# Joining the maxima of the next pair's first head ahead of the projection's low half

## The diff under test

In VectorE's `second_head(n)`, the call `join_maxima(n + 1, 0)` now stands behind `roots(7)`, ahead of `project_lo(n + 2, 0)` and `top_steps(n, 1, 0)`. Nothing else is changed; all other engines' programs are as before.

```diff
                     if more:
                         max_piece(n + 1, 0, 5)
                     roots(7)
+                    if more:
+                        join_maxima(n + 1, 0)
                     if ahead:
                         project_lo(n + 2, 0)
                     top_steps(n, 1, 0)
-                    if more:
-                        join_maxima(n + 1, 0)
                     roots(8)
                     if n > 0:
                         outputs_lo(n - 1, 1)
```

## What the kernel has to compute

```python
h = concatenate([layernorm_tokens(patchify(x) @ W), txt], axis=1)      # (4, 768, 256)
xn = rmsnorm(layernorm(h))
q, k, v = xn @ Wq, xn @ Wk, xn @ Wv                                    # 16 heads of 64
sim = where(causal_mask, -max, q @ k.T * 64 ** -0.5)
attn = softmax(sim, axis=-1)
h = h + (sigmoid(xn @ Wg) * (attn @ v)) @ Wout
...
top_p, top_idx = top_k(softmax(layernorm(h) @ gate_w).T, 192)
h = h + scatter_add(gelu(rows(top_idx) @ w1) @ w2 * top_p)
```

## Where the time went without the edit

| what | value |
|---|---|
| time, median of 3 runs | 1137.53 us (1131.24 to 1146.47) |
| the profiled execution: its own time | 1141.61 us |
| the profiled execution: its span | 1139.8 us |
| mean granted clock of TensorE | 0.979 |
| PE busy | 1050.6 us (92%) |
| DVE busy | 820.1 us (72%) |
| ACT busy | 708.1 us (62%) |
| POOL busy | 651.2 us (57%) |
| chain that ended last | PE 62%, DVE 19%, ACT 6%, DMA 5%, issue 5%, POOL 2% |

### Its profile

One profiled execution on the slowest core, in us unless ns is written; L12 is line 12 of the kernel. 1 busy time (PEld: TensorE's weight loads), 2 busy tenths in 40 slices (PEclk: granted clock), 3 DMA queues, 4 the chain that ended last, 5 costly groups with the idle time before them and its releaser, 6 DMA issues.

```text
span 1139.8 us, 27262 instructions
## 1 busy us (share of the span) xinstructions
PE 1050.6 (92%) x10314; PEld 897.5 (79%) x10315; DVE 820.1 (72%) x2353; ACT 708.1 (62%) x1628; POOL 651.2 (57%) x662
## 2 busy tenths in 40 slices
PE   7888998999999899999899998998889999799996
PEld 3667876788787688878678776776689999799996
DVE  5567678667858867776878898888575898366651
ACT  2376665676655667656566765567756867386862
POOL 0386655666645556755556664556916786544433
PEclk9899999999999999999999999999999999899998
DMA  5252221223432112433111232214235755665552
GB/s 169 71 122 60 72 53 41 67 53 64 106 88 52 43 47 55 90 89 89 43 46 44 51 75 66 74 47 120 68 103 150 199 168 125 170 166 161 145 139 28
DMA packets 86061, 103.08 MB, mean 90 GB/s; under 512 B 19930, under 2 KB 79194, under 8 KB 85930
## 3 DMA queue, kind: packets, MB, share of 16 engines
q1 hardware_dynamic: 68830, 81.82, 26.5%
q0 software_dynamic: 9488, 13.64, 6.4%
q10 hardware_dynamic: 7612, 5.88, 2.3%
HBM read 50.67 MB, written 12.73 MB: 56 GB/s over the span
## 4 chain that ended last, share of the span: by engine, by line
PE 62%; DVE 19%; ACT 6%; DMA 5%; issue 5%; POOL 2%; SPq 1%; ACTq 0%; DVEq 0%; POOLq 0%
PE pj_b L818 28%; PE mx_b L818 5%; PE st_b L818 4%; DVE mx_b L1637 4%; PE mx_b L848 4%; PE st_b L866 4%; PE st_b L870 4%; PE o_b L891 3%; PE o_b L895 3%; PE o_b L893 3%; DVE mx L1640 2%; PE tr_b L906 1%; POOL p_lo L728 1%; DVE mx L1646 1%; PE st_b L869 1%
## 5 line engine op out<-in xcount | busy, mean ns | idle before, releaser
L728 POOL TENSOR_TENSOR p_lo<-p,p_hi 128x512 f16<-128x512 f32 (+1 forms) x384 | 396.5, 1045 | 308.5 <-ACT p_hi L1332 306.4
L1331 ACT ACTIVATE p<-st_b 128x512 f32<-128x512 f32 (+1 forms) x384 | 207.7, 541 | 134.4 <-PE o_b L895 69.1
L1332 ACT ACTIVATE p_hi<-st_b 128x512 f16<-128x512 f32 (+1 forms) x384 | 208.6, 543 | 0.0
L1637 DVE CUSTOM_DVE_ANT_0 mx_b<-mx_b,mask_q 128x128 f32<-128x128 f32 (+3 forms) x384 | 163.8, 466 | 12.1 <-PE mx_b L848 11.9
L870 PE MATMUL st_b<-query_max,key_max 65*128 65x512 f16 (+3 forms) x512 | 158.0, 309 | 0.0
L866 PE MATMUL st_b<-query_both,key_both 128*128 128x512 f16 (+3 forms) x512 | 148.7, 310 | 4.7 <-ACT p_hi L1332 2.7
L891 PE MATMUL o_b<-v_hi,p_hi 128*128 128x65 f16 x1344 | 140.2, 195 | 8.2 <-DVE heads_out L1662 4.6
L848 PE MATMUL mx_b<-key_both,query_both 128*128 128x512 f16 (+3 forms) x512 | 126.5, 312 | 20.1 <-DVE mx L1637 11.0
L891 PEld LDWEIGHTS o_b<-v_hi,p_hi 128*128 128x128 f16 x1344 | 123.4, 98 | 23.4 <-DVE heads_out L1662 12.3
L893 PE MATMUL o_b<-v_lo,p_hi 128*128 128x64 f16 x1344 | 139.2, 193 | 0.0
L895 PE MATMUL o_b<-v_hi,p_lo 128*128 128x65 f16 x1344 | 139.1, 194 | 0.0
(11 more groups left out here) (217 smaller groups left out, 2968.3 us busy)
## 6 DMA issues: line engine op xcount, KB each, us to landing
w_raw<-in_L_ffn_w SPq DMA_DIRECT2D x60, 512.0 KB, 5.4
query_both<-cut_q_hi SPq DMA_DIRECT2D x128, 96.0 KB, 2.2
key_both<-cut_k_hi SPq DMA_DIRECT2D x64, 96.0 KB, 2.2
key_both<-cut_k_lo SPq DMA_DIRECT2D x64, 96.0 KB, 2.2
query_max<-cut_q_lo SPq DMA_DIRECT2D x64, 96.0 KB, 2.2
key_max<-cut_k_hi SPq DMA_DIRECT2D x64, 96.0 KB, 2.2
ffn_rows<-xn SPq DMA_DIRECT2D x4, 768.0 KB, 4.5
w_raw<-in_L_ffn_w ACTq DMA_DIRECT2D x4, 512.0 KB, 4.5
```

What stands on the lines that cost most here:

```text
L728: pool.tensor_tensor(p_lo[:, hd, at:at + w], p32[:, e % RING32, 0:w], p_hi[:, hd, at:at + w], ALU.subtract).then_inc(p_lo_done, 1)
L1331: act.activation(p32[:, e % RING32, 0:w], st_b[:, i % 2, 0:w], ACT.Exp, scale=SCALE)
L1332: act.activation(p_hi[:, hd, at:at + w], st_b[:, i % 2, 0:w], ACT.Exp, scale=SCALE).then_inc(st_free, 1)
L1637: r = dve.tensor_tensor_reduce(scores, scores, mask_q[:, 512 - w:512], 1.0, MASKED, ALU.add, ALU.max, mx[:, hd, col:col + 1])
```

## Forecast, written ahead of the run

The prediction took TensorE to bound the stage of the pairs, busy for 92% of the span. From 1137.5 us it added 1.7 us for later low halves and subtracted 0.5 us given back: 1138.7 us, between 1131 and 1146.

## On the chip

New time over old: 1.0055, so slower.

| what | before | after |
|---|---|---|
| time, median of 20 runs each | 1142.88 us | 1148.06 us (1143.79 to 1154.05) |
| ratio | | 1.0055, 95% interval 1.004 to 1.007 |
| the profiled execution: its own time | 1141.61 us | 1147.91 us |
| the profiled execution: its span | 1139.8 us | 1146.1 us |
| mean granted clock | 0.979 | 0.977 |

The change makes the kernel slower by about 6.3 us (0.0055 x 1142.88), well inside 2% but clear of noise. The means of the 20 runs lie 6.2 us apart (1142.15 and 1148.38), the medians 5.2. In a second session the same kernel measured 1.0060 (1.0040 to 1.0081).

A forecast was written before the change was run, and what follows sets the result against it.

The forecast's parts named there:

- The gate: Ahead of turning the maxima: TensorE also waits for aT_lo, 4.8 us in 4 times, so an earlier join alone gains nothing.
- the 8.6 us of waits that looked like a prize: TensorE's turning of the maxima waits for the join, 8.6 us in 15 times; little of it can be had.
- The delay between the read of the accumulator and the join: On VectorE, a join straight behind the read starts 0.17 us after it; low halves come later, at most 5.1 us in 30 pairs.
- a third of the delay, 1.7 us: Share of the low halves' delay, at most 5.1 us in 30 pairs, that was counted on the path.
- the projection has another bank to fill: Reason given, beside ACT often being VectorE's next wait, for counting only a third of the delay, 1.7 us.
- Sum: 1137.5 + 1.7 - 0.5 = 1138.7 us: Whole kernel: start 1137.5 us, plus 1.7 us of delay on the path, minus 0.5 us given back in nine pairs.
- The prediction's way to slower: Moved join meets GpSimd's subtraction in all 30 pairs: 24 us, 1161.8 us; slower by over 2% given 0.02.
- The 0.5 us given back in the nine pairs with steps of the choice: In nine pairs the join passes ahead of the steps of the choice, perhaps giving back 0.5 us.
- The start of the sum: The time of the kernel before, taken as 1137.5 us, to which the forecast's terms were added.
- The stated range: Time of the changed kernel between 1131 and 1146 us; within 2% given 0.97.

## Afterwards

### Why the prediction was wrong

The main cause of the measured 1.0055: the moved join makes VectorE's later instructions late, up to the second low half of the turned outputs, and TensorE waits for that half ahead of turning the maxima. TensorE's waits at that place rose from 14.7 to 20.4 us in the traces, beside a growth of the time by about 6.3 us; 5.0 us of this rise are the same in a second trace of the changed kernel. 3.07 us of it lie in three of 31 pairs (4, 12 and 20), where the delay of some 0.2 us puts a small VectorE instruction, the ninth step of the token roots, behind the start of a GpSimd subtraction, whose end it then waits for. (The low half is the part of a factor that VectorE writes; turning the maxima is TensorE's transposition of the six columns of row maxima.)

- The gate was named rightly: that an earlier join lets the turning start no earlier, as TensorE also waits for the second low half of the turned outputs, which VectorE writes behind it in either order. Of the 8.6 us of waits that looked like a prize, 0.42 us stood at a moved join, in pair 0, which has no such half to wait for; it was gained. In pair 23 of the changed kernel the join was done at 632.69 us and the turning started at 634.24, 0.09 us behind the end of that half. With the join moved ahead of the steps of the choice but behind the projection's low half, the ratio to before was 1.0016 (0.9993 to 1.0038) and the idle time of pairs 22 to 28 stayed as it was.
- The delay between the read of the accumulator and the join was sized rightly, 0.17 us a pair. The low halves behind it came a little later than that, in pair 23 the projection's by 0.25 us and the turned outputs' by 0.20. That a third of the delay, 1.7 us, was counted on the path came close by luck: twelve pairs show together 1.9 us more idle time, but the reason given, that the projection has another bank to fill, was beside the point, as the path goes over the turned outputs.
- The step that failed: "Sum: 1137.5 + 1.7 - 0.5 = 1138.7 us". For the change it has +1.2 us; about 5 us by the medians and 6 by the ratio were measured. It counted the delay as a plain shift and left out what the shift collides with. In pairs 4, 12 and 20 the ninth root step took 1.06 us instead of 0.15 and ended with GpSimd's subtraction; TensorE's idle time there went from 0.35 to 1.38 us, +3.07 us in three pairs. With the join moved in these three pairs alone the ratio to before was 1.0036 (1.0011 to 1.0062); with it moved in all the others, 1.0012 (0.9986 to 1.0037). With the subtraction beside it replaced by a write of zeros in these pairs, the root step took 0.15 us and the kernel was 3.6 us faster than the changed one beside it by the medians, though the intervals of the two ratios (1.0017 to 1.0053 and 1.0040 to 1.0081) overlap.
- The prediction's way to slower had the right mechanism at the wrong instruction. It asked whether the moved join, of two SBUF operands, would meet GpSimd's subtraction in 30 pairs, at 24 us. At its new place the join took clearly longer only in pair 9 (1.15 us, before 0.36) and in pair 1 (4.21 us, before 3.70); in the three pairs that cost most, the subtraction met the root step behind it. What a move delays has to be held against the other engines' timelines, and not the moved instruction alone.
- The 0.5 us given back in the nine pairs with steps of the choice did not come. Of these, pairs 22 to 28 lost 0.17 to 0.18 us each. The half that holds TensorE stands behind the steps in both orders, so passing them gave nothing, as the prediction's own argument on the gate had it.
- The start of the sum failed too, and by more: 1137.5 us was a median of three executions between 1131 and 1146, and twenty gave 1142.88 us. Of the 9.4 us between the forecast and the measured 1148.06 us, 5.4 come from this start. With the same terms on the right start the sum would have been 1142.9 + 1.2 = 1144.1, still 4 us short. The stated range was no wider than the spread of those three executions, with no room above it for a slower kernel.

The Trainium skill, "SBUF — State Buffer", section "Who interferes with whom", says that a VectorE instruction with two SBUF inputs contends with a GpSimd instruction that reads SBUF but not with one that only writes it. The traces agree: the root step took 1.06 us beside the subtraction and 0.15 us beside the write of zeros. The Trainium skill, "SBUF — State Buffer", section "SBUF: two separate sides", says that of two such instructions the one that starts first gets the shared pair of ports for its whole length. The traces agree here too: started 0.11 us behind the subtraction, the root step ended with it. The low half of the turned outputs, with one operand in PSUM, took its usual 0.55 us beside a running subtraction.

What stays open: with the second low half straight behind the moved join the turning's waits fell to 11.8 us, 2.9 below before, and yet the kernel measured 1.0034 (1.0009 to 1.006); a lower granted clock (0.9773 against 0.9787) accounts for about half of that by an estimate from the executions of before. About 1 us of the 6.3 is also not located: 5.0 us of added waits stand in both traces of the changed kernel. The gate explains where the changed kernel waits more; it doesn't explain why that order isn't faster. Nor do the times alone confirm the collision's share: with the root step put behind that half, the idle time in the three pairs fell to 0.4 us and the kernel measured 1.0014, but one beside it that kept the collision (a different GpSimd piece was replaced) measured 1.0018.

### What to carry to other kernels

Before moving an instruction forward, find the last of the waits that hold the consumer: where another producer stood behind it on the same engine in both orders, the move gave nothing and cost 0.17 to 0.18 us in pairs 22 to 28. An instruction that needs the result just written is better off with one independent instruction in between: straight behind the read of the accumulator the join started 0.17 us after it and held back what followed, while behind a low half of 0.55 us its wait was met. And a shift of a tenth of a microsecond isn't always worth a tenth: look at which short instructions behind it have two SBUF operands, and whether a GpSimd instruction starts near them.

### What the runs showed of the hardware

A VectorE instruction on 128x2 elements with two SBUF operands that started 0.11 us behind a GpSimd subtraction of 1.16 us was held to its end (1.06 us); the same instruction, where both started in the same hundredth of a microsecond, wasn't (0.15 us).

Single executions of one kernel differ by more than the whole effect, and the granted clock goes with it: the kernel before took 1130.12 us at a mean granted clock of 0.988 and 1145.55 us at 0.974, the changed kernel 1143.79 us at 0.983 and 1154.05 us at 0.971. A single profiled span says nothing of half a per cent (the changed kernel's two were 1146.1 and 1138.1 us); the idle time ahead of the moved joins' turnings, pair by pair, was the same in both to 0.02 us in all pairs but 1 and 9.
